# Causal attention of a macaron block: fp32r high and low halves in zero-padded lane tiles, later groups projected inside the attention, maxima over up to 1024 keys

## The chip, the cores and the metric

The kernel runs as one program on the 8 cores of one Trainium2 chip, with no traffic between them. Each core computes the 256 output tokens that it owns, and the tokens before them on which these depend. The metric is the device time of the slowest core, in microseconds (us).

## The reference

Six residual steps are applied to x, of shape (2, 1024, 128). The change touches only the second, a causal attention of 16 heads of 8 dimensions; the layer norms, mixtures, window attentions and the encoder attention around it stay as they are.

```python
def _L0_attn_ref(x, W_attn, b_attn, W_proj, b_proj):
    qkv = x @ W_attn + b_attn
    q, k, v = jnp.split(qkv, 3, axis=-1)          # each to (B, 16, L, 8)
    scores = jnp.einsum('bhqd,bhkd->bhqk', q, k) / jnp.sqrt(jnp.float32(Hd))
    scores = jnp.where(causal[None, None], scores, -jnp.inf)
    probs = jax.nn.softmax(scores.astype(jnp.float32), axis=-1)
    o = jnp.einsum('bhqk,bhkd->bhqd', probs, v)
    return o.transpose(0, 2, 1, 3).reshape(B, L, D) @ W_proj + b_proj
...
x = x + 0.5 * _L0_ffn_ref(_layernorm(x, axis=-1), ...)
x = x + _L0_attn_ref(_layernorm(x, axis=-1), ...)
x = x + 0.5 * _L0_ffn_ref(_layernorm(x, axis=-1), ...)
x = x + 0.5 * _L1_ffn_ref(x, ...)
x = x + _L1_attn_ref(x, ...)
x = x + 0.5 * _L1_ffn_ref(x, ...)
```

## The kernel before

The program is a row of phases. Between two phases all engines meet, and GpSimd clears the semaphores of an earlier one. The causal attention is `causal_block`, with the tags `a1...`: `feature_norm` (a1n) normalises 1024 tokens, `causal_qkv` (a1q) projects them, `narrow_attention` (a1x) attends, `project` (a1z) adds the output. The encoder attention (b1) uses the same `narrow_attention`.

Sixteen heads are four groups of four lanes, one lane a head. The last 512 tokens are queries, all 1024 are keys. `causal_qkv` makes keys and queries in fp32 on TensorE (L1350), then VectorE and ScalarE cut each into three bf16 pieces (`cut_parts`, L1289, L1279, L1299). SyncE writes the pieces to DRAM (L1222) and reads them back (L1235, L1247) as `k_slot` and `q_slot`, whose 72 rows hold all nine products of pieces, for one group at a time. Nothing in a1x can start before the first of these loads lands.

`narrow_attention` makes two passes over the scores. In the first, an item `("max", g, qt, lane, k0, width)` is one product of 128 queries with up to 512 keys into one of three PSUM banks (L1711), plus a mask product where the piece ends at the diagonal (L1715), and VectorE reduces it to maxima (L1861). When a group's 32 items are reduced, seven small VectorE instructions make its negative maxima in three bf16 pieces, the item `("turn", g)` turns them on TensorE (L1753), and a DMA puts them under the queries (L1619), so that the second pass gives scores less their maximum. In the second pass a unit (g, kt) is 128 keys against the queries from `lo` on: `scores(u, pair)` makes two lanes in a two-bank tile (L1783), ScalarE takes one exp for both (L1897), GpSimd clears the square on the diagonal (L1673), and `values(u)` multiplies all four lanes by v in fp32 (L1797). Per group, kt 0 to 4 are 512 queries wide, then 384, 256 and 128. Items `sum` (L1758) and `inverse` (L1763) finish a group.

One list, `order`, sets TensorE's order, and VectorE takes the items in the same order. `due(u)` says how many first-pass items stand ahead of unit u. 53 items come ahead of unit 0, and in those each product has a second one with zeros before it (L1709), which is there to keep TensorE busy. The rest is spread over units 0 to 18 by their width. `scores(u + 1, ...)` stands ahead of `values(u)`, so ScalarE has the next unit's scores while TensorE multiplies values.

## Time and profile before

| what | value |
|---|---|
| median of 3 runs | 856.59 us (855.00 to 865.67) |
| the profiled execution's own time | 855.37 us |
| its span on the slowest core, core 4 | 853.7 us |
| spans of the 8 cores | 839.1 to 853.7 us |
| mean granted TensorE clock of core 4 | 0.882 of full speed |
| TensorE busy | 689.2 us, 81% of the span |
| VectorE busy | 533.0 us, 62% |
| ScalarE busy | 353.7 us, 41% |
| GpSimd busy | 209.8 us, 25% |

The profile is one execution, on its slowest core. Times inside it are counted from the span's start. The span leaves out 1.67 us of the execution's time. The shares are means over many phases, so the stretch from 122 to 279 us, where the causal attention lies, is read by itself. L numbers are lines of the kernel before; a matmul's duration runs from its start to its modelled end and overlaps the next, so the pitch (start to start) is what it costs when they follow each other.

### The profile page before, as it was taken

How to read it: one execution, taken by the hardware profiler on the slowest of the kernel's cores; microseconds unless marked ns; L12 is line 12 of the kernel's file. 1: busy time of each engine (PE TensorE's matmuls, PEld its weight loads, DVE VectorE, ACT ScalarE, POOL GpSimd, SP SyncE). 2: the span in 40 equal slices, each digit the busy share in tenths (PEclk: the TensorE clock that was granted, in tenths of full speed). 3: DMA queues.
4: the chain of work that ended last, by engine and by line, in shares of the span. 5: the costliest groups of instructions: out<-in, count | busy, mean ns of one | idle time of the engine just before them, and what ended most of it. 6: DMA issues, size and time to landing. Idle time of an engine off the chain costs nothing. (4 is left out here: it accounts for less than half of the span.)

```text
span 853.7 us, 11417 instructions; the slowest of 8 cores (839.1 to 853.7 us)
## 1 busy us (share of the span) xinstructions
PE 689.2 (81%) x3611; PEld 445.5 (52%) x3619; DVE 533.0 (62%) x1182; ACT 353.7 (41%) x737; POOL 209.8 (25%) x261
## 2 busy tenths in 40 slices
PE   7799983789988799675797799719999977678788
PEld 5577762233333578463345798402244266544687
DVE  2599965688831259467983688439884133665276
ACT  3344543025546245223472455330355712255355
POOL 1465503001111114179702354001000000600033
PEclk9899998789989699787898999759999975779899
DMA  3423003111000021315300664322210002100183
GB/s 86 138 87 111 1 25 97 48 43 31 15 1 1 1 75 38 128 38 148 112 1 1 140 119 88 101 59 44 78 47 2 20 0 100 42 24 1 24 97 87
DMA packets 39411, 49.05 MB, mean 57 GB/s; under 512 B 13487, under 2 KB 30063, under 8 KB 38967
## 3 DMA queue, kind: packets, MB, share of 16 engines
q1 hardware_dynamic: 39351, 48.32, 22.9%
q8 instruction: 29, 0.48, 0.2%
q14 instruction: 31, 0.25, 0.1%
HBM read 44.28 MB, written 2.45 MB: 55 GB/s over the span
## 5 line engine op out<-in xcount | busy, mean ns | idle before, releaser
L1861 DVE TENSOR_REDUCE a1x_maxima<-a1x_bank 128x1 f32<-128x512 f32 (+3 forms) x128 | 68.4, 584 | 22.9 <-PE a1x_bank L1711 16.0
L1897 ACT ACTIVATE a1x_probs<-a1x_e_bank 128x1024 f32<-128x1024 f32 (+3 forms) x64 | 52.1, 864 | 69.2 <-PE a1x_e_bank L1783 68.8
L1861 DVE TENSOR_REDUCE b1x_maxima<-b1x_bank 128x1 f32<-128x512 f32 x96 | 60.0, 681 | 19.5 <-PE b1x_bank L1711 19.1
L1897 ACT ACTIVATE b1x_probs<-b1x_e_bank 128x1024 f32<-128x1024 f32 x48 | 46.4, 1022 | 60.4 <-PE b1x_e_bank L1783 60.4
L1711 PE MATMUL a1x_bank<-a1a_k_slot,a1a_q_slot 72*128 72x512 bf16 (+3 forms) x128 | 44.0, 367 | 13.6 <-DMA a1a_q_slot<-scratch_causal_q_parts 11.9
L1711 PE MATMUL b1x_bank<-b1a_k_slot,b1a_q_slot 72*128 72x512 bf16 x96 | 37.4, 403 | 18.8 <-DMA b1a_q_slot<-scratch_enc_q_parts 18.4
L1673 POOL TENSOR_SCALAR_AFFINE_SELECT a1x_probs<-a1x_probs 128x256 f32<-128x256 f32 x32 | 12.9, 406 | 110.0 <-ACT a1x_probs L1897 109.6
L683 ACT ACTIVATE f1e_high<-f1e_hidden 128x512 fp32r<-128x512 f32 x36 | 22.8, 633 | 38.2 <-DVE f1e_hidden L703 38.1
L316 ACT ACT_TABLE_LOAD x8 | 10.3, 1283 | 63.2 <-PEq L59 63.2
L1783 PE MATMUL a1x_e_bank<-a1a_q_slot,a1a_k_slot 75*128 75x512 bf16 (+3 forms) x128 | 33.0, 353 | 1.9 <-ACT a1x_probs L1897 1.6
L136 POOL TENSOR_TENSOR g_w_low<-g_w_raw,g_w_high 128x384 fp32r<-128x384 f32 x32 | 32.4, 1011 | 2.6
L703 DVE TENSOR_TENSOR f1e_hidden<-f1e_hidden,f1e_share 128x512 f32<-128x512 f32 x36 | 30.2, 838 | 2.8 <-DMA f1e_share<-scratch_combine 2.5
L1797 PE MATMUL a1x_o_bank<-a1x_probs,a1a_v_aug 128*32 128x512 f32 (+3 forms) x256 | 29.8, 538 | 1.0 <-POOL a1x_probs L1673 0.6
L696 DVE TENSOR_TENSOR f1e_hidden<-f1e_gate_up,f1e_gated 128x512 f32<-128x512 f32 x36 | 24.6, 683 | 7.3 <-ACT f1e_gated L672 7.3
L605 DVE TENSOR_TENSOR f1e_low<-f1e_hidden,f1e_high 128x512 fp32r<-128x512 f32 x27 | 27.1, 1005 | 3.1 <-ACT f1e_high L683 0.7
L644 PE MATMUL f1e_gate_up<-f_h_high,f_w_high 128*128 128x512 f32 x72 | 28.3, 394 | 0.0
L644 PE MATMUL f1e_gate_up<-f_h_high,f_w_low 128*128 128x512 f32 x72 | 28.1, 390 | 0.0
L644 PE MATMUL f1e_gate_up<-f_h_low,f_w_high 128*128 128x512 f32 x72 | 28.1, 390 | 0.0
L1783 PE MATMUL b1x_e_bank<-b1a_q_slot,b1a_k_slot 75*128 75x512 bf16 x96 | 27.0, 381 | 0.8 <-ACT b1x_probs L1897 0.5
L1709 PEld LDWEIGHTS b1x_bank<-zero_bf 128*128 128x128 bf16 x52 | 5.5, 105 | 40.5 <-DVE b1x_maxima L1861 20.5
L1797 PE MATMUL b1x_o_bank<-b1x_probs,b1a_v_aug 128*32 128x512 f32 x192 | 25.6, 605 | 0.7 <-ACT b1x_probs L1897 0.7
L238 POOL MEMSET b1f_eps_col<- 128x2 f32 x1 | 0.1, 99 | 104.7 <-SPq L59 104.7
(595 smaller groups left out, 1939.4 us busy)
## 6 DMA issues: line engine op xcount, KB each, us to landing
g_w_raw<-in_win_experts SPq DMA_DIRECT2D x32, 192.0 KB, 2.4
g1e_share<-scratch_combine SPq DMA_DIRECT2D x32, 192.0 KB, 3.9
f1e_share<-scratch_combine SPq DMA_DIRECT2D x9, 512.0 KB, 4.4
g2e_share<-scratch_combine SPq DMA_DIRECT2D x32, 128.0 KB, 3.5
f_w_raw<-in_moe_w SPq DMA_DIRECT2D x9, 384.0 KB, 4.5
a1a_k_slot<-scratch_causal_k_parts SPq DMA_DIRECT2D x12, 192.0 KB
f2e_share<-scratch_combine SPq DMA_DIRECT2D x9, 256.0 KB, 4.3
b1x_window<-scratch_bias_table SPq DMA_DIRECT2D x6, 320.0 KB, 3.9
```

The lines of the kernel that those rows point to most:

```text
L136: pool.tensor_tensor(self.low[:, k, :], raw, self.high[:, k, :], ALU.subtract).then_inc(self.low_done, 1)
L605: engine.tensor_tensor(low[s][:], hidden[s][:], high[s][:], ALU.subtract).then_inc(low_done[by_pool[j]], 1)
L644: mm = pe.matmul(gate_up[j % BANKS][:, which, 0:C], a[:, k, at], b[:, chunk(n, C)], start=(part == 0), stop=(part == 2))
L683: act.activation(high[j % SLOTS][:], hidden[j % SLOTS][:], ACT.Copy).then_inc(high_done, 1)
L696: dve.tensor_tensor(hidden[s][:], gate_up[j % BANKS][:, 1, 0:C], gated[s][:], ALU.mult).then_inc(product_done, 1)
L703: dve.tensor_tensor(hidden[s][:], hidden[s][:], share[k % SHARES][:, chunk(n, C)], ALU.mult).then_inc(hidden_done, 1)
L1673: pool.affine_select(square, square, [[0, 2], [1, 128]], ALU.is_ge, 0.0, base=0, channel_multiplier=-1).then_inc(cleared, 1)
L1711: mm = pe.matmul(into[:, 0:width], q_slot[s][0:PRODUCTS, lane, chunk(qt, 128)], k_slot[s][0:PRODUCTS, lanes.head(lane), k0:k0 + width], st ...
L1783: mm = pe.matmul(e_bank[pair][:, a, 0:width], k_slot[s][0:ROWS, lanes.head(lane), chunk(kt, 128)], q_slot[s][0:ROWS, lane, lo:], start=Tru ...
L1797: mm = pe.matmul(o_bank[32 * lane:32 * lane + 32, lo:], v_aug[:, head, kt, :], probs[u % 2][:, lane, 0:width], start=first, stop=u == last ...
L1861: dve.tensor_reduce(maxima[:, k0 // NC, col:col + 1], from_bank[:, 0:width], AX, ALU.max).then_inc(taken, 1)
L1897: act.activation(probs[u % 2][:, 2 * pair:2 * pair + 2, 0:width], e_bank[pair][:, :, 0:width], ACT.Exp, scale=scale).then_inc(exp_done, 1)
```

## The change

Lines of the changed kernel are named L2122 and the like; the two numberings are different.

- **Keys and queries.** `Rows` takes the place of `Narrow`. The weights are laid out on the host so that one product gives a group's 128 rows: 32 a lane, with the 8 dimensions three times, two rows that are 1 for the keys, and zeros. ScalarE reads each accumulator twice (`cut`), and one subtraction leaves the fp32r high half in some rows and the low half in the others. `q_slot[g]` holds the four lanes of a group together; `k_pad[s][lane]` is a tile of 128 rows in which only the lane's 32 are not zero, so a product with 128 rows picks out one lane. Nothing goes through DRAM.
- **Where they are made.** `causal_qkv` makes group 0 only. The nine projections of groups 1 to 3 stand between the first items of the attention (`project`), GpSimd subtracts, and SyncE copies the keys to their padded tiles inside SBUF. There are three sets of padded tiles, zeroed by GpSimd in a1n, by VectorE in a1q and by GpSimd in a1x.
- **First pass.** An item is 128 queries against all their 640 to 1024 keys in one of two double banks, so there are 64 reductions in place of 128. The products with zeros are gone. A turn is four fp32 transposes (L2140), and VectorE adds them to `q_slot` (L2203).
- **Second pass.** Scores and exps go lane by lane through three banks, `probs` has three buffers, and the diagonal is masked by a product on TensorE (L2169) where GpSimd cleared it.
- **Order.** 18 maxima and one turn stand ahead of unit 0 (53 items before), the rest up to unit 22: two an unit at most, but 6, 8 and 9 in the units 6, 14 and 22, since a group's turn must stand ahead of its first scores.

The first items on TensorE, before (zero products between the items, one bank each):

```order
L1709 MATMUL a1x_bank<-zero_bf 128x512
L1711 MATMUL a1x_bank<-a1a_k_slot,a1a_q_slot 128x512
L1709 MATMUL a1x_bank<-zero_bf 128x128
L1711 MATMUL a1x_bank<-a1a_k_slot,a1a_q_slot 128x128
L1715 MATMUL a1x_bank<-a1x_mask,a1x_ident_bf 128x128
```

and now (`a1a_k_pad_0` is lane 0 of the padded tiles, L2110 a projection of a later group):

```order
L2122 MATMUL a1x_bank<-a1a_k_pad_1,a1a_q_slot 128x512
L2122 MATMUL a1x_bank<-a1a_k_pad_1,a1a_q_slot 128x128
L2125 MATMUL a1x_bank<-a1a_mask,a1a_ident_bf 128x128
L2110 MATMUL a1x_e_bank<-h,a1c_attn_qk_w 128x512
L2122 MATMUL a1x_bank<-a1a_k_pad_2,a1a_q_slot 128x512
L2122 MATMUL a1x_bank<-a1a_k_pad_2,a1a_q_slot 128x128
L2125 MATMUL a1x_bank<-a1a_mask,a1a_ident_bf 128x128
L2110 MATMUL a1x_e_bank<-h,a1c_attn_qk_w 128x512
```

The products with zeros are gone, and a fp32 projection stands after each of nine items.

TensorE around the last group's turn, before (units 18 and 19, each first-pass item one product and its mask):

```order
L1711 MATMUL a1x_bank<-a1a_k_slot,a1a_q_slot 128x512
L1715 MATMUL a1x_bank<-a1x_mask,a1x_ident_bf 128x128
L1797 MATMUL a1x_o_bank<-a1x_probs,a1a_v_aug 32x512 x4
L1753 MATMUL a1x_bank<-a1x_ident_bf,a1x_max_parts 48x128
L1763 MATMUL a1x_bank<-ident,a1x_inverse_wide 128x128 x4
L1783 MATMUL a1x_e_bank<-a1a_q_slot,a1a_k_slot 128x512 x4
```

and now (units 22 and 23; L2179 is `values`, L2166 `scores`):

```order
L2179 MATMUL a1x_o_bank<-a1x_probs,a1a_v_aug 32x256 x4
L2166 MATMUL a1x_e_bank<-a1a_q_slot,a1a_k_pad_3 128x128
L2169 MATMUL a1x_e_bank<-a1a_mask,a1a_ident_bf 128x128
L2122 MATMUL a1x_bank<-a1a_k_pad_3,a1a_q_slot 128x512
L2122 MATMUL a1x_bank<-a1a_k_pad_3,a1a_q_slot 128x384
L2125 MATMUL a1x_bank<-a1a_mask,a1a_ident_bf 128x128
L2122 MATMUL a1x_bank<-a1a_k_pad_0,a1a_q_slot 128x512 x2
L2125 MATMUL a1x_bank<-a1a_mask,a1a_ident_bf 128x128
```

The turn has moved from unit 18 to the end of unit 22, directly ahead of the first scores of group 3, and six of the nine items of that unit stand behind its `values`.

The diff, cut to its core. First the padded tiles and the projection of group 0:

```diff
+class Rows:
...
+    def __init__(self, phase, early):
+        self.early = early
+        self.q_slot = [phase.sb(f"q_slot{g}", [128, NC], F32R) for g in range(GROUPS)]
+        self.k_pad = [[phase.sb(f"k_pad{s}_{lane}", [128, L], F32R) for lane in range(LANES)]
+                      for s in range(PADS)]
+        self.v_aug = phase.sb("v_aug", [128, NH, K_TILES, 32])
+        self.neg_wide = phase.sb("neg_wide", [128, Q_TILES, LANES, LANE])
...
+    def prepare_first(self, pool):
+        for pad in self.k_pad[0]:
+            pool.memset(pad[:].bitcast(F32), 0.0).then_inc(self.set, 1)
+        pool.wait_ge(self.set, LANES)
...
+    def cut(self, act, acc, m, g, part, high, cut_done):
+        kind = self.early["causal_kind"]
+        act.activation(part, acc, ACT.Identity, bias=self.kind_bias[:, 0, m, g:g + 1],
+                       scale=kind[:, m, 0:1]).then_inc(cut_done, 1)
+        act.activation(high, acc, ACT.Identity, bias=self.kind_bias[:, 1, m, g:g + 1],
+                       scale=kind[:, m, 1:2]).then_inc(cut_done, 1)
...
+        def key_rows(engine, i, lane, done):
+            at, rows_at = items[i][1], lane_rows(lane)
+            engine.tensor_tensor(rows.k_pad[0][lane][rows_at, at:at + NC], part[i][rows_at, :],
+                                 high[i][rows_at, :].bitcast(F32), ALU.subtract).then_inc(done, 1)
...
+            for i in range(2):
+                pool.wait_ge(cut_done, 2 * i + 2)
+                key_rows(pool, i, LANES - 1, rows_done_by_pool)
+                pool.wait_ge(rows_done_by_pool, i + 1)
...
+            early.wait(pe)
+            for i, (m, at) in enumerate(items):
+                start = at if m else CTX - NEAR
+                pe.matmul(acc[i][:], early["attn_qk_w"][:, m, 0, :], h[:, start:start + NC], start=True,
+                          stop=True).then_inc(acc_done, 1)
...
+        def _(dve):
+            for pad in rows.k_pad[1]:
+                dve.memset(pad[:].bitcast(F32), 0.0).then_inc(zeroed, 1)
+            early.wait(dve)
...
+            for i in range(2):
+                dve.wait_ge(cut_done, 2 * i + 2)
+                for lane in range(BY_VECTOR):
+                    key_rows(dve, i, lane, rows_done)
+            dve.wait_ge(cut_done, 2 * N)
+            dve.tensor_tensor(rows.q_slot[0][:], part[2][:], high[2][:].bitcast(F32), ALU.subtract
+                              ).then_inc(rows_done, 1)
```

Then the attention itself, which is a new function:

```diff
+    tiles = [(g, m, at) for g in range(1, groups) for m, at in ((1, 0), (1, NC), (0, 0))]
+    NT = len(tiles)
...
+    firsts = [("max", g, qt, lane) for g in range(groups) for qt in range(Q_TILES) for lane in range(LANES)]
+    per_group = Q_TILES * LANES
+    BEHIND = 2
+    for g in reversed(range(groups)):
+        firsts.insert(min((g + 1) * per_group + BEHIND, len(firsts)), ("turn", g))
+    NF = len(firsts)
+    lead = firsts.index(("turn", 0)) + 1
+    def due(u):
+        share = lead + (NF - lead) * u / (NU - 2 * K_TILES / 3)
+        need = firsts.index(("turn", units[min(u + 1, NU - 1)][0])) + 1
+        return NF if u >= NU else min(NF, max(need, round(share)))
+    dues = [due(u) for u in range(NU + 1)]
+    later = {}
+    for g in range(groups):
+        later.setdefault(min(last_unit[g] + 2, NU), []).append(("sum", g))
+        later.setdefault(min(last_unit[g] + 3, NU), []).append(("inverse", g))
+    order = []
+    for j, item in enumerate(firsts[:dues[0]]):
+        order.append(("item", item))
+        if 1 <= j <= NT:
+            order.append(("project", j - 1))
+    order += [("scores", 0, lane) for lane in range(SCORES)]
+    for u in range(NU):
+        share = firsts[dues[u]:dues[u + 1]]
+        ahead = [("scores", u + 1, lane) for lane in range(LANES)] if u + 1 < NU else []
+        first = [("scores", 0, LANES - 1)] if u == 0 else []
+        order += first + [("item", item) for item in share[0:1]] + ahead[0:1]
+        order += [("item", item) for item in share[1:2]] + ahead[1:3]
+        order += [("item", item) for item in share[2:3]]
+        order += [("values", u)] + ahead[3:4]
+        order += [("item", item) for item in share[3:] + later.get(u, [])]
+    order += [("item", item) for item in later[NU]]
+    items = [step[1] for step in order if step[0] == "item"]
+    place = {item: m for m, item in enumerate(items)}
...
+            for g in range(1, groups):
+                sp.wait_ge(rows_done, 3 * (g - 1) + 2)
+                if g == 2:
+                    sp.wait_ge(zeroed, LANES)
+                if g >= PADS:
+                    sp.wait_ge(e_done, LANES * (last_unit[g - PADS] + 1))
+                for lane in range(LANES):
+                    at = lane_rows(lane)
+                    sp.dma_start(k_pad[g % PADS][lane][at, :].bitcast(F32), k_rows[g - 1][at, :].bitcast(F32)
+                                 ).then_inc(pads_loaded[g], 16)
...
+        def _(pool):
+            for k, (g, m, at) in enumerate(tiles):
+                into = k_rows[g - 1] if m else q_slot[g]
+                pool.wait_ge(cut_done, 2 * k + 2)
+                pool.tensor_tensor(into[:, at:at + NC], part[k % CUTS], high[k % CUTS], ALU.subtract
+                                   ).then_inc(rows_done, 1)
+                if k == 2:
+                    for pad in k_pad[2]:
+                        pool.memset(pad[:].bitcast(F32), 0.0).then_inc(zeroed, 1)
...
+            def project(k):
+                g, m, at = tiles[k]
+                if k >= SCORES:
+                    pe.wait_ge(cut_done, 2 * (k - SCORES) + 2)
+                start = at if m else CTX - NEAR
+                pe.matmul(e_bank[k % SCORES][:], early["attn_qk_w"][:, m, g, :], h[:, start:start + NC],
+                          start=True, stop=True).then_inc(projected, 1)
...
+                into = bank[place[item] % BANKS]
+                if place[item] == first_item[g] and g >= 1:
+                    pe.wait_ge(pads_loaded[g], 16 * LANES)
+                    pe.wait_ge(rows_done, 3 * g)
+                for k0 in range(0, keys(qt), NC):
+                    width = min(NC, keys(qt) - k0)
+                    diagonal = k0 + width == keys(qt)
+                    mm = pe.matmul(into[:, k0:k0 + width], q_slot[g][:, chunk(qt, 128)],
+                                   k_pad[g % PADS][lane][:, k0:k0 + width], start=True, stop=not diagonal)
+                    if diagonal:
+                        mm = pe.matmul(into[:, k0 + width - 128:k0 + width], rows.ident_bf[:], rows.mask[:, 0, :],
+                                       start=False, stop=True)
+                return mm
...
+            def scores(u, lane):
+                g, kt, lo, width = units[u]
+                k = LANES * u + lane
+                if k == 0:
+                    pe.wait_ge(cut_done, 2 * NT)
+                if lane == 0 and (u == 0 or units[u - 1][0] != g):
+                    pe.wait_ge(taken, place["turn", g] + 1)
+                if k >= SCORES:
+                    pe.wait_ge(exp_done, k - SCORES + 1)
+                into = e_bank[k % SCORES]
+                diagonal = kt * 128 >= q_at
+                mm = pe.matmul(into[:, 0:width], k_pad[g % PADS][lane][:, chunk(kt, 128)], q_slot[g][:, lo:],
+                               start=True, stop=not diagonal)
+                if diagonal:
+                    mm = pe.matmul(into[:, 0:128], rows.ident_bf[:], rows.mask[:, 1, :], start=False, stop=True)
+                mm.then_inc(e_done, 1)
...
+                if kind == "turn":
+                    dve.tensor_tensor(q_slot[g][:], from_bank[:, 0:NC], q_slot[g][:].bitcast(F32), ALU.add
+                                      ).then_inc(taken, 1)
...
+                    _, _, qt, lane = item
+                    dve.tensor_reduce(neg[:, s, qt, lane:lane + 1], from_bank[:, 0:keys(qt)], AX, ALU.max,
+                                      negate=True).then_inc(taken, 1)
+                if kind == "max" and m == last_item[g]:
+                    dve.wait_ge(taken, m + 1)
+                    if g >= 1:
+                        dve.wait_ge(done, place["turn", g - 1] + 1)
+                    dve.tensor_copy(neg_wide[:, :, :, TERMS].bitcast(F32R), neg[:, s, :, :]).then_inc(cut, 1)
+                    dve.wait_ge(cut, g + 1)
+                    dve.tensor_tensor(neg_wide[:, :, :, TERMS + 1], neg[:, s, :, :], neg_wide[:, :, :, TERMS],
+                                      ALU.subtract).then_inc(neg_done, 1)
```

## Rows read from the trace of the kernel before

**Rows 1.** Busy time and granted clock (PEclk) by stage, core 4

```profile
133.10:148.00 14.90, 5.60 (x22) 3.71 (x22) 8.70 (x17) 5.55 (x9) 2.71 (x2) 0.78 0.52 128
148.00:154.70 6.70, 0.03 (x1) 0.16 (x3) 0.00 (x0) 1.28 (x1) 0.53 (x2) 0.50 0.46 126
154.70:184.60 29.90, 27.25 (x126) 11.15 (x128) 26.82 (x58) 0.00 (x0) 0.00 (x0) 0.82 0.14 39
184.60:242.10 57.50, 54.58 (x375) 20.95 (x373) 47.66 (x103) 34.75 (x42) 6.50 (x16) 1.00 0.07 18
```

**Rows 2.** Timeline of a1n and a1q: start us, us, engine, line

```profile
130.02 2.66 POOL L1195 MEMSET a1a_v_aug<- 128x3072 f32 x1
...
133.18 2.81 PE L1350 MATMUL a1q_acc<-h,a1c_attn_qk_w 128*128 128x512 f32 x6 [2.73 <-PEq L59]
...
134.59 1.90 POOL L1339 TENSOR_TENSOR a1q_tile_bias<-a1c_attn_v_b,valid 128x1024 f32<-128x1024 f32 x1 [1.91 <-issue]
...
137.62 1.28 DVE L1299 TENSOR_TENSOR a1q_rest<-a1q_rest,a1q_k_parts 128x512 f32<-128x512 f32 x2
...
140.80 2.68 DVE L1369 SCALAR_TENSOR_TENSOR a1a_v_aug<-a1q_v_acc,valid,a1q_tile_bias 128x128 f32<-128x128 f32 x8
...
145.03 2.24 SPq L1247 DMA_DIRECT2D a1a_q_slot<-scratch_causal_q_parts  x3
```

**Rows 3.** The reductions by form, and four in a row on the timeline

```profile
L1861 DVE TENSOR_REDUCE a1x_maxima<-a1x_bank 128x1 f32<-128x512 f32 x80 | 51.0, 683 | 16.7 <-PE a1x_bank L1711 16.0 <-PE a1x_bank L1715 0.5
...
L1861 DVE TENSOR_REDUCE a1x_maxima<-a1x_bank 128x1 f32<-128x128 f32 x16 | 4.1, 285 | 0.6 <-PE a1x_bank L1715 0.5
...
192.57 2.49 DVE L1861 TENSOR_REDUCE a1x_maxima<-a1x_bank 128x1 f32<-128x512 f32 x4 [0.17 <-PE a1x_bank L1715]
```

**Rows 4.** Busy time and granted clock in four stretches of a1x

```profile
154.70:158.50 3.80, 3.80 (x13) 1.58 (x12) 2.67 (x4) 0.00 (x0) 0.00 (x0) 0.50 0.20 78
...
175.40:182.30 6.90, 6.75 (x30) 3.46 (x31) 5.46 (x12) 0.00 (x0) 0.00 (x0) 0.52 0.39 93
242.10:243.80 1.70, 0.00 (x0) 0.00 (x0) 1.20 (x7) 0.00 (x0) 0.00 (x0) 1.00 0.02 5
243.90:249.60 5.70, 5.70 (x21) 2.53 (x21) 0.97 (x2) 1.94 (x2) 0.81 (x2) 0.50 0.01 2
```

**Rows 5.** TensorE from one values step to the next, group 0

```profile
191.09 1.06 PE L1797 MATMUL a1x_o_bank<-a1x_probs,a1a_v_aug 128*32 128x512 f32 x8
192.08 0.39 PE L1711 MATMUL a1x_bank<-a1a_k_slot,a1a_q_slot 72*128 72x512 bf16 x1
192.31 0.22 PE L1715 MATMUL a1x_bank<-a1x_mask,a1x_ident_bf 128*128 128x128 bf16 x1
192.37 0.38 PE L1711 MATMUL a1x_bank<-a1a_k_slot,a1a_q_slot 72*128 72x512 bf16 x1
...
194.16 1.07 PE L1797 MATMUL a1x_o_bank<-a1x_probs,a1a_v_aug 128*32 128x512 f32 x8
```

**Rows 6.** Weight loads by tile (ns min/median/max), and products of 256 and 128 columns

```profile
L1711 PEld LDWEIGHTS a1x_bank<-a1a_k_slot,a1a_q_slot x128: 95/98/181, 154.3 to 240.4; 72*128 72x128 bf16 x128
L644 PEld LDWEIGHTS g2e_gate_up<-g_h_high,g_w_high x64: 186/192/331, 806.6 to 846.5; 128*128 128x128 f32 x64
...
838.20 0.28 PE L644 MATMUL g2e_gate_up<-g_h_high,g_w_high 128*128 128x256 f32 x1
838.32 0.28 PE L644 MATMUL g2e_gate_up<-g_h_low,g_w_high 128*128 128x256 f32 x1
...
425.63 1.09 PE L928 MATMUL g1a_turned<-ident,g1a_probs 128*128 128x128 f32 x8
```

**Rows 7.** GpSimd subtraction of 128x512 into fp32r, all engines' groups

```profile
L548 POOL TENSOR_TENSOR f_h_low<-h,f_h_high 128x512 fp32r<-128x512 f32 x3 | 3.8, 1267 | 0.2
```

**Rows 8.** VectorE and ScalarE on 512 columns of PSUM

```profile
L1845 DVE TENSOR_TENSOR a1c_att<-a1x_bank,a1x_o_sb 128x512 f32<-128x512 f32 x4 | 2.8, 688 | 6.0 <-PE a1x_bank L1763 6.0
...
L1910 ACT ACTIVATE a1x_o_sb<-a1x_o_bank 128x512 f32<-128x512 f32 x4 | 2.4, 602 | 1.2 <-PE a1x_o_bank L1797 1.2
```

315 lines of the change are left out of this document (242 added, 73 removed).

## The prediction

> **What bounds the kernel now.** I read the table by stage first, since the shares of the whole span mix phases with different limits. From 133.1 to 148.0 us [rows 1] no engine is busy throughout, and from 148.0 to 154.7 us none works at all, while the DMA share is 0.46: the keys and queries go out to DRAM and come back, and the attention waits for them. From 154.7 to 184.6 us VectorE is busy 26.8 of 29.9 us and ScalarE not at all: 53 items of the first pass ahead of unit 0, paced by reductions. From 184.6 to 242.1 us TensorE is busy 54.6 of 57.5 us: the second pass, with the rest of the first between, is TensorE's. The timeline says so too: from 191.09 to 194.16 us it has no gap, one `values` step of 0.99, four scores of 0.23, four items of 0.23 and four masks of 0.06, together 3.07 [rows 5]. So a gain or loss ahead of unit 0 counts in full, and after it each column on TensorE counts.
>
> **Removed: the way through DRAM.** Before, the first product starts at 154.7 us [rows 1]. After, the last work of a1q is on VectorE. The projections end as before (six passes of 0.43, two a product) [rows 2]. ScalarE's first cut waits for four small GpSimd instructions, where the bias stood at 134.6; with them and two reads of 0.60 [rows 8] the first pair is cut at 136.8, an estimate. VectorE then has seven subtractions at 0.64 and the eight value instructions in 2.68 [rows 2], which ends at 144.0. Its four memsets of 1024 columns lie ahead, from 133.2 on, and are hidden as long as they take under 3.6 us. GpSimd's memset goes at 0.87 ns a column [rows 2], which is 3.6 us, and at VectorE's 1.04 ns of a reduction they would take 4.3 and cost 0.7. GpSimd's four memsets in a1n, 3.6 us by the same row, fit into its wait there, with nothing to spare. A phase change took about 1.3 us with its start-up (the last DMA issue ends at 147.3, the next stage begins at 148.0 [rows 1, 2]). First product: 145.3 us, **9.4 us earlier**. The twelve copies of keys are 128 KB each, issued in the stretch with nothing else in SyncE's queue, and those of group 1 can start when two tiles are cut, some 7 us in, and are wanted by item 16, some 20 us in: hidden, unless four copies took over 10 us.
>
> **The stretch ahead of unit 0.** A reduction costs (683 - 285) / 384 = 1.04 ns a column, and four of 512 columns in a row take 2.49, so 0.60 each and 0.07 fixed [rows 3]. Widths of 640, 768, 896 and 1024 then cost 0.74, 0.87, 1.00 and 1.13. That merging pairs saves only 64 times 0.07, 4.5 us of VectorE in all, and where TensorE is the bound it saves nothing. On TensorE an item is 0.35 to 0.48 at full clock, a projection 0.87. The first ten items with nine projections are 4.0 + 7.8 = 11.9, and 1.9 more, since the first 3.8 us run at the 1.2 GHz level as they did after the last idle stretch [rows 4]: 13.8, paced by TensorE. From the tenth item on VectorE paces: 7 reductions, 7.5, less 0.9 that overlaps the last projection and with 0.4 until the eleventh product is there; two small instructions in place of seven, 0.4; two reductions of 640, 1.5; the wait for the transposes, 0.4; the addition, 0.69 [rows 8]. That is **24 us**, where 29.9 stood. GpSimd's nine subtractions of 1.27 [rows 7] and four memsets take 15 us, and end before the first exp of unit 1 wants their buffers. So the first scores come at 169.3 us in place of 184.6: **15.3 us gained**.
>
> **Given back in the second pass.** All in TensorE time, as that is the bound.
> - Fewer items were done ahead: 14592 columns of 53248, where the 53 had done 20992. 6400 columns at 0.23 per 512 [rows 5], with the masks of six items: **+3.2**.
> - The diagonal mask moves from GpSimd to TensorE: 64 products of 128 columns. The pitch of one is 0.06 [rows 5]: +4.0. Behind each of these and of the 46 masks of the first pass now comes a load of four-byte weights, which is 187 ns long where the bf16 load is 96 [rows 6]. Behind 256 columns it is hidden (pitch 0.12), and eight fp32 transposes of 128 columns take 1.09, a pitch of 0.135 [rows 6]; were that the pace, 142 short products would cost 0.07 more each, 9.9. I take **+6** of 4.0 to 13.9, nearer the low end, as many of them stand where TensorE waits anyway. The GpSimd clears leave with their waits, **-2** with the coarse pairs of exps; from 0 to -6 is possible, as TensorE is idle for 2.9 of the 57.5 us [rows 1] and the modelled ends of its products may hide as much again, an estimate.
> - ScalarE takes four exps of 512 in place of two of 1024. At 0.60 each [rows 8] that is 2.4 a unit, under the 3.07 of TensorE: nothing where items lie between, at most 0.3 a unit in the last group's five wide units.
> - Three turns of four transposes, 0.54 each in place of one product: **+1.2**.
> - The bunching. A turn is now just ahead of its group's first scores. Unit 14 holds reductions of 1.00, 4 times 1.13 and 2 times 0.74, 7.0 in sum, then 0.4 for the maxima, 0.4 for the transposes, 0.7 for the addition and 0.3 of latency: 8.8 us, in which TensorE has work for 5.6. Unit 6 likewise 6.6 against 4.4, unit 22 10.6 against 6.4. Sum 9.6; the wait that stood before the last turn, 1.7 us from 242.1 to 243.8 [rows 4], is part of this from now on: **+7.7**. VectorE waits for nothing else, and behind its waits for a turn only that group's reductions are queued.
> - The clock. After that same wait TensorE ran 5.7 us at the 1.2 GHz level, and so it did for 6.9 us from 175.4 [rows 4], after the first turn. One such stretch costs 2.9 us where TensorE is the bound. The one in the last turn stays. There are now three more turns with TensorE half idle ahead of them; I count one: **+2.9**, of 0 to 8.6.
>
> Sum: 3.2 + 6 - 2 + 1.2 + 7.7 + 2.9 = 19.0 lost, 15.3 gained: 3.7 us slower than the execution profiled, 859.1. Its own time is 855.4, 1.2 under the median of the runs: **860 us**.
>
> On the weight load the Trainium skill has a rule against this change. "TensorE: Matmul & The Clock Gate", section "Weight-path perf modes", says that the fast weight load is on for 128 weights whose type is not FP32. The two loads of rows 6, 187 and 96 ns, agree with it for fp32r. By the rule the high end would hold for each short product, and the sum would be 868.
>
> **The rivals.**
> - *The gain stays.* The bunches are covered, because in the units ahead of them TensorE has few items and VectorE runs early, and the short products stay at 0.06. For it: the six units ahead of each bunch have at most two items each. Against it: `order` lets VectorE run ahead by two banks only. Left are 3.2 + 4.0 - 4 + 1.2 + 2 = 6.4 lost against 15.3 gained: 848.
> - *Faster by over 2%.* The same, and a unit takes 0.3 less, since with exps by lane TensorE never waits for ScalarE: 32 units, 9 us, 839. Against it: TensorE's 3.07 in rows 5 has no wait in it.
> - *Slower by over 2%.* The clock falls ahead of each of the four turns, 5.7 us more than I count, and the short products take the pace of the transposes, 7.9 more; together 874. If products of fewer than 256 columns in fp32r, which no row shows, went at fp32's pace (0.21 for 128), 32 of them add 2.6: 876. [...] The Trainium skill, same page, section "Part 4: PE-mode transpose", says that transposes do not count as activity for the clock; by that rule this rival's clock is the likely one, and it alone gives 866. The trace does not separate that, since at both falls of rows 4 TensorE also stood idle.
> - *It doesn't do what it says.* The projections hold the start up, because each waits for ScalarE's two reads (1.2 a tile against TensorE's 1.3): the first scores come at 175, and the time is 866. This lies in the forecast's range.
>
> **How the numbers follow.** The forecast, with the fourth rival in it, has 0.50 (853 to 868), the gain that stays 0.22 (843 to 852), faster by over 2% 0.11, slower 0.17. Two per cent, 17 us, is about what a measurement of this kernel tells from no change, so the borders are 839.5 and 873.7. Faster than 839.5: 0.13 with the edge of the second case. Slower than 873.7: 0.17. Same: 0.70. A range from 843 to 875 leaves out some 0.12 below and 0.08 to 0.10 above.
>
> **What would show it.** In the profile after: the first product of a1x near 145, first exp near 170; ScalarE idle for 5 us and more at the end of units 6, 14 and 22; the granted clock 0.5 for some us after one or more turns; masks at a pitch over 0.06; the last `values` some 107 us after the first scores. Wrong would make it: a full unit well under 2.8 us, no idle ScalarE at the turns, or a start later than 150.

## The result, and the profile after

| | before | after |
|---|---|---|
| median of the runs, us | 856.59 | 869.77 |
| ratio, 95% interval | | 1.0132, 1.0080 to 1.0185 |
| profiled execution, us | 855.4 | 867.1 |
| its span, slowest core, us | 853.7 (core 4) | 865.3 (core 7) |

The change makes the kernel slower by 1.3%, where I had predicted 0.4% (860 us). Some executions of either kernel run one die at a lower clock and take longer; the ratios leave them out, and where single cores of a profile show the same, the median of the eight cores stands beside the mean. Where the time went is seen from four marks on TensorE: the first projection of keys, the first product of the attention, the first scores, the start of the last `values`. Means of the eight cores, in us, read from each core's timeline:

| stretch | before | after | difference |
|---|---|---|---|
| first projection to first product of a1x | 22.6 | 14.6 | -8.0 |
| first product of a1x to first scores | 30.7 | 24.4 | -6.3 |
| first scores to last `values` | 85.6 | 117.4 | +31.8 |
| sum | 139.0 | 156.4 | +17.4 |
| last `values` to the end of the span | 575.5 | 572.7 | -2.8 |

The diff does not touch what the last line holds; in the other runs below it is 572 to 577 too, and single cores lie between 568 and 584. It is scatter, and it is why stages are compared below wherever they can be, and times of the whole only as ratios over several runs.

The windows of the three stretches on the slowest core answer to [rows 1] (columns: us, busy time with count for each engine, granted clock, DMA share, GB/s):

```profile
133.20:147.80 14.60, 5.78 (x22) 3.88 (x22) 12.74 (x19) 4.12 (x6) 8.41 (x10) 0.80 0.00 0
147.80:172.30 24.50, 20.72 (x76) 11.25 (x77) 18.41 (x21) 13.66 (x19) 14.85 (x13) 0.91 0.19 43
172.30:289.70 117.40, 107.74 (x638) 55.54 (x639) 52.76 (x67) 61.50 (x131) 0.00 (x0) 0.93 0.02 6
```

The DMA share of the start is gone. The second pass is 117.4 us long, and TensorE is busy for 107.7 of them: more work, some of it at the lower clock, and 9.7 us of idle time. Before, on core 5, it was busy for 78.2 of 85.1 us, with 7.0 idle.

Timeline of the stage a1q, answering to [rows 2] (start, duration, engine, line, names, forms; in brackets what it waited for):

```profile
133.50 0.91 DVE L1958 MEMSET a1a_k_pad<- 128x1024 f32 x1 [1.95 <-PEq L59]
...
136.69 0.78 ACT L1880 ACTIVATE a1q_part<-a1q_acc,a1a_kind_bias,a1c_causal_kind 128x512 f32<-128x512 f32 x1
136.72 0.91 DVE L1958 MEMSET a1a_k_pad<- 128x1024 f32 x1 [0.16 <-issue]
137.24 3.73 POOL L1910 TENSOR_TENSOR a1a_k_pad<-a1q_part,a1q_high 32x512 fp32r<-32x512 f32 x2
...
137.55 6.20 DVE L1910 TENSOR_TENSOR a1a_k_pad<-a1q_part,a1q_high 32x512 fp32r<-32x512 f32 x6
...
143.78 0.69 DVE L1974 TENSOR_TENSOR a1a_q_slot<-a1q_part,a1q_high 128x512 fp32r<-128x512 f32 x1
144.38 2.86 DVE L1963 SCALAR_TENSOR_TENSOR a1a_v_aug<-a1q_v_acc,valid,a1q_tile_bias 128x128 f32<-128x128 f32 x8
```

The four memsets on VectorE have a pitch of 1.07 and end at 137.6, 0.8 after the first pair of cuts. The six subtractions of keys then take 1.04 each, and GpSimd's two take 1.87 each in the same time, where the prediction had 0.64.

The reductions by width, answering to [rows 3] (count, then busy time and mean ns of one), and the weight loads, answering to [rows 6]:

```profile
L2166 PEld LDWEIGHTS a1x_e_bank<-a1a_q_slot,a1a_k_pad 128*128 128x128 f32 x128 | 25.6, 211 | 33.6 <-ACT a1x_probs L2259 25.8 <-issue 4.0 <-DVE a1a_q_slot L2203 3.2
...
L2122 PEld LDWEIGHTS a1x_bank<-a1a_k_pad,a1a_q_slot 128*128 128x128 f32 x92 | 15.2, 198 | 5.0 <-DVE a1x_neg L2222 3.9 <-DVE a1c_att L2219 0.2 <-DVEq L2217 0.2
...
L2222 DVE TENSOR_REDUCE a1x_neg<-a1x_bank 128x1 f32<-128x1024 f32 x12 | 14.0, 1216 | 1.0 <-PE a1x_bank L2125 0.9
L2222 DVE TENSOR_REDUCE a1x_neg<-a1x_bank 128x1 f32<-128x896 f32 x12 | 12.7, 1087 | 8.7 <-PE a1x_bank L2125 8.7
...
L2222 DVE TENSOR_REDUCE a1x_neg<-a1x_bank 128x1 f32<-128x640 f32 x10 | 8.0, 818 | 8.8 <-PE a1x_bank L2125 8.8
...
L2169 PEld LDWEIGHTS a1x_e_bank<-a1a_mask,a1a_ident_bf 128*128 128x128 bf16 x64 | 6.1, 96 | 4.6 <-issue 1.8
```

Columns cost what they cost before (398 ns for 384 columns more), and a load of four-byte weights is 211 ns long in the mean where one of bf16 is 96. Next a full unit of the second pass without a gap, answering to [rows 5]. From here on TensorE's rows alone are shown:

```profile
179.69 1.06 PE L2179 MATMUL a1x_o_bank<-a1x_probs,a1a_v_aug 128*32 128x512 f32 x8
180.69 0.50 PE L2166 MATMUL a1x_e_bank<-a1a_q_slot,a1a_k_pad 128*128 128x512 f32 x1
181.03 0.51 PE L2122 MATMUL a1x_bank<-a1a_k_pad,a1a_q_slot 128*128 128x512 f32 x2
181.38 0.23 PE L2125 MATMUL a1x_bank<-a1a_mask,a1a_ident_bf 128*128 128x128 bf16 x1
181.42 0.48 PE L2166 MATMUL a1x_e_bank<-a1a_q_slot,a1a_k_pad 128*128 128x512 f32 x1
181.74 0.51 PE L2122 MATMUL a1x_bank<-a1a_k_pad,a1a_q_slot 128*128 128x512 f32 x2
...
182.77 0.64 PE L2179 MATMUL a1x_o_bank<-a1x_probs,a1a_v_aug 128*32 128x512 f32 x4
```

From `values` to `values` it is 3.08 us, for four scores and two items of 768 columns. Read the starts: the score behind `values` starts at 180.69 and the item behind it at 181.03, a pitch of 0.34 where 0.23 stood before. The mask starts at 181.38, the score at 181.42, but the item behind that score only at 181.74, 0.36 behind the mask. Before, a mask and the 512 columns behind it took 0.28 (192.31 to 192.59).

Last, the bunches and the clock, answering to [rows 4]; the first row is the end of unit 14 and its turn, the fourth that of unit 22:

```profile
229.00:234.00 5.00, 3.17 (x13) 1.99 (x11) 3.16 (x6) 0.35 (x1) 0.00 (x0) 0.66 0.00 0
234.00:237.50 3.50, 3.45 (x17) 1.38 (x20) 0.00 (x0) 3.18 (x7) 0.00 (x0) 0.50 0.00 0
237.50:241.00 3.50, 3.50 (x12) 1.14 (x12) 0.00 (x0) 1.51 (x4) 0.00 (x0) 0.53 0.00 0
...
258.00:267.00 9.00, 5.70 (x33) 3.07 (x32) 8.06 (x10) 0.64 (x3) 0.00 (x0) 1.00 0.00 0
267.00:269.50 2.50, 1.72 (x9) 0.80 (x11) 0.69 (x1) 0.77 (x2) 0.00 (x0) 0.73 0.03 7
269.50:272.00 2.50, 2.45 (x12) 1.09 (x12) 0.00 (x0) 2.18 (x5) 0.00 (x0) 0.59 0.00 0
```

ScalarE's timeline has the two longest waits of the stretch (the idle time is in brackets, with what ended it):

```profile
233.65 1.09 ACT L2259 ACTIVATE a1x_probs<-a1x_e_bank 128x512 f32<-128x512 f32 x2 [6.69 <-PE a1x_e_bank L2166]
...
268.73 1.08 ACT L2259 ACTIVATE a1x_probs<-a1x_e_bank 128x512 f32<-128x512 f32 x2 [8.63 <-PE a1x_e_bank L2166]
```

ScalarE stands idle for 6.7 and 8.6 us ahead of the first scores of groups 2 and 3, and VectorE is busy for 8.06 of the 9.0 us of the fourth window, in which TensorE has 5.7. On this core the granted clock falls to 0.50 at 230.6, when TensorE has waited again and again for reductions in unit 14, and stays there for 10.2 us (the 0.66, 0.50 and 0.53 of the first three windows); around turn 3 it is at 0.50 for 3.4 us, and behind turn 1 it stays at 1.00. A third fall, of 3.4 us, comes at turn 0, just behind the first scores. ScalarE's wait at the end of unit 6 is 3.45 us, short of the 5 that the prediction named.

The cores of this one execution differ, and this prices the clock. On cores 4 and 5 it stays at 1.00 around turn 2. Unit 14 and the two behind it, first on core 7 and then on core 4:

```profile
225.70:234.30 8.60, 6.23 (x30) 3.44 (x29) 6.33 (x9) 0.93 (x3) 0.00 (x0) 0.78 0.00 0
234.30:241.20 6.90, 6.85 (x25) 2.52 (x24) 0.00 (x0) 4.58 (x10) 0.00 (x0) 0.53 0.00 0
```

```profile
224.00:231.50 7.50, 5.12 (x31) 2.82 (x29) 6.37 (x9) 0.55 (x2) 0.00 (x0) 1.00 0.00 0
231.50:236.90 5.40, 4.70 (x28) 1.75 (x27) 0.00 (x0) 4.85 (x11) 0.00 (x0) 1.00 0.00 0
```

From `values` to `values` unit 14 takes 8.66 us on core 7 and 7.51 on core 4, units 15 and 16 together 6.90 and 5.36: the 10.2 us at 0.50 cost 2.7. Cores 4 and 5, with more of the low clock around turn 3, need 115.8 for the stretch in place of 117.4; core 6, with falls at turns 0, 1 and 3, needs 120.2.

### The profile page after: what moved, and what is told of

Read it like the earlier page. It is cut to its first block and busy times, and to the rows that moved or that the text cites. A ratio compares the mean times of both kernels' runs of the same rounds, so it can differ in the third digit from the quotient of the medians.

```text
span 865.3 us, 11454 instructions; the slowest of 8 cores (855.9 to 865.3 us)
## 1 busy us (share of the span) xinstructions
PE 710.3 (82%) x3661; PEld 470.5 (54%) x3661; DVE 529.5 (61%) x1100; ACT 373.3 (43%) x816; POOL 221.3 (26%) x252
## 3 DMA queue, kind: packets, MB, share of 16 engines
HBM read 41.21 MB, written 1.27 MB: 49 GB/s over the span
## 5 line engine op out<-in xcount | busy, mean ns | idle before, releaser
L2259 ACT ACTIVATE a1x_probs<-a1x_e_bank 128x512 f32<-128x512 f32 (+3 forms) x128 | 60.1, 520 | 61.2 <-PE a1x_e_bank L2166 36.6
L2222 DVE TENSOR_REDUCE a1x_neg<-a1x_bank 128x1 f32<-128x640 f32 (+3 forms) x64 | 62.9, 1019 | 32.8 <-PE a1x_bank L2125 32.6
L2166 PE MATMUL a1x_e_bank<-a1a_q_slot,a1a_k_pad 128*128 128x512 f32 (+3 forms) x128 | 52.2, 467 | 4.3 <-DVE a1a_q_slot L2203 3.2
L2122 PE MATMUL a1x_bank<-a1a_k_pad,a1a_q_slot 128*128 128x512 f32 (+3 forms) x128 | 44.1, 429 | 6.1 <-DVE a1x_neg L2222 4.8
L2166 PEld LDWEIGHTS a1x_e_bank<-a1a_q_slot,a1a_k_pad 128*128 128x128 f32 x128 | 25.6, 211 | 33.6 <-ACT a1x_probs L2259 25.8
L1635 PE MATMUL b1x_bank<-zero_bf 128*128 128x512 bf16 x52 | 22.1, 425 | 17.9 <-DMA b1a_q_slot<-scratch_enc_q_parts 17.5
L2179 PE MATMUL a1x_o_bank<-a1x_probs,a1a_v_aug 128*32 128x512 f32 (+3 forms) x256 | 30.3, 547 | 0.4 <-ACT a1x_probs L2259 0.4
L2122 PEld LDWEIGHTS a1x_bank<-a1a_k_pad,a1a_q_slot 128*128 128x128 f32 x128 | 22.1, 202 | 14.3 <-DVE a1x_neg L2222 7.1
```

Of the source, the lines that this page charges most:

```text
L2122: mm = pe.matmul(into[:, k0:k0 + width], q_slot[g][:, chunk(qt, 128)], k_pad[g % PADS][lane][:, k0:k0 + width], start=True, stop=not diagonal)
L2166: mm = pe.matmul(into[:, 0:width], k_pad[g % PADS][lane][:, chunk(kt, 128)], q_slot[g][:, lo:], start=True, stop=not diagonal)
L2179: mm = pe.matmul(o_bank[32 * lane:32 * lane + 32, lo:], v_aug[:, g * LANES + lane, kt, :], probs[u % PROBS][:, lane, 0:width], start=first ...
L2222: dve.tensor_reduce(neg[:, s, qt, lane:lane + 1], from_bank[:, 0:keys(qt)], AX, ALU.max, negate=True).then_inc(taken, 1)
L2259: act.activation(probs[u % PROBS][:, lane, 0:width], e_bank[k % SCORES][:, 0:width], ACT.Exp, scale=scale).then_inc(exp_done, 1)
```

## Experiments

Ten kernels were run, all edits of the changed kernel, some on top of one another. The number to look at is the stretch from first scores to last `values`, as a mean of eight cores: 85.6 before, 117.4 after. Two theories stood against each other for the 12.8 us by which the prediction missed this stretch (19.0 predicted, 31.8 measured): bunching with the clock, and the weight loads behind short products. The clock falls at other turns in other runs, so a difference of two means can hold a microsecond or two of it; where that matters, cores with the same falls are compared.

**Spreading the items.**

```diff
-        share = lead + (NF - lead) * u / (NU - 2 * K_TILES / 3)
+        share = lead + (NF - lead) * u / (NU - 10)
```

> One number in the rule for the items is changed: the items of the first pass are spread over 22 units in place of 26.7, so that the units ahead of the turns hold 4, 3 and 2 items in place of 6, 8 and 9. Columns, products and exps stay the same. In the changed kernel the first scores to the start of the last values take 117.6 us on most cores (85.3 before). If the bunching costs what the prediction gave it (7.7 us) and the low clock that follows a bunch goes with it (2.9 or more), the stretch takes 107 to 110 us, ScalarE has no idle time of 5 us in it, and the ratio to the kernel before falls from 1.013 to about 1.002. If the loss is in the short products and the weight loads alone, TensorE is simply full and the stretch stays at 116 to 118. If VectorE is what holds every unit, the units with three reductions become longer and the stretch stays over 113.

Measured: 104.5 us, 12.9 less, and a ratio to the kernel before of 1.0004 (0.9973 to 1.0035). So one number in one line takes back the whole loss of the change. 104.5 lies below the 107 to 110 expected. On core 1:

```profile
205.00:223.00 18.00, 18.00 (x111) 9.23 (x110) 10.99 (x14) 10.18 (x20) 0.00 (x0) 1.00 0.00 1
223.00:241.00 18.00, 18.00 (x127) 10.10 (x125) 12.86 (x18) 11.56 (x25) 0.00 (x0) 1.00 0.00 1
```

TensorE has no gap from 205 to 241 us, units with three reductions among them, and VectorE is busy for 23.9 of these 36. The bunching is real, and the 12.9 us are more than the 10.6 that I had for it and for the clock together. On core 2 the only low clock in the stretch is the 3.4 us at turn 0, and it takes 103.3:

```profile
172.40:275.70 103.30, 99.69 (x638) 53.15 (x638) 52.88 (x67) 61.97 (x131) 0.00 (x0) 0.98 0.03 6
```

**Leaving out the masks.**

```diff
-                mm = pe.matmul(into[:, 0:width], ..., start=True, stop=not diagonal)
-                if diagonal:
-                    mm = pe.matmul(into[:, 0:128], rows.ident_bf[:], rows.mask[:, 1, :], start=False, stop=True)
+                mm = pe.matmul(into[:, 0:width], ..., start=True, stop=True)
...
+ (the same for rows.mask[:, 0, :] in first_pass)
```

The attention then sees later tokens too, so this prices the masks and is no kernel to use.

> Leaves out the causal mask in both passes: the 110 short products of 128 columns that add the mask (46 in the first pass, 64 in the second) are gone, everything else stays. If each costs 0.06 us and exposes 0.07 us of the four-byte weight load behind it, the stretch from first scores to last values (117.6 us) loses up to 14 us, less what lies where TensorE waits anyway: 104 to 107 us. If a mask costs its 0.06 alone, it loses 6 us or less: 111 to 113 us. If the bunches ahead of the turns and the clock carry the whole loss, it stays over 115.

Measured: 109.8, 7.6 less, 0.069 for each of the 110. That lies between the two, as masks in a bunch seem to cost little: unit 14, ahead of turn 2, takes 8.05 us here and 8.66 with masks, and unit 22 11.04 and 10.60. All four hold some time at the lower clock, and not the same, so this shows it only roughly. In a full unit with two masks, 3.08 becomes 2.82: 0.13 each, of which 0.06 are the mask's own, with all operands still fp32r. So 0.07 us of the four-byte load are exposed behind a mask, as the prediction had them at its high end.

**Two-byte keys and queries.**

```diff
-        self.q_slot = [phase.sb(f"q_slot{g}", [128, NC], F32R) for g in range(GROUPS)]
-        self.k_pad = [[phase.sb(f"k_pad{s}_{lane}", [128, L], F32R) ...
+        self.q_slot = [phase.sb(f"q_slot{g}", [128, NC], BF16) for g in range(GROUPS)]
+        self.k_pad = [[phase.sb(f"k_pad{s}_{lane}", [128, L], BF16) ...
...
-        k_rows = [p.sb(f"k_rows{g}", [128, L], F32R) for g in range(1, groups)]
+        k_rows = [p.sb(f"k_rows{g}", [128, L], BF16) for g in range(1, groups)]
```

> Keys and queries are kept as bf16 in place of fp32r (so the scores are those of rounded operands); masks, items, order and counts of products stay. Their weight loads should take 96 us/1000 in place of 187 and hide behind products of 128 columns and behind the values. If exposed four-byte loads are what was mis-sized (0.07 us behind each of 110 masks, 0.11 behind the values of 32 units), the stretch from first scores to last values goes from 117.6 to 106 to 108 us and the product behind a mask or the values has a pitch of 0.23. If the masks' own time, the bunching and the clock carry the loss, it stays over 114. Subtractions, the addition and the memsets write two-byte words, which may take the start of the scores some 1 us earlier.

(The first figure there is meant as 96 ns.) Measured: 105.4, 12.0 less, with masks, items and their order as they were. A full unit takes 2.73 us, and its rows show where the 0.35 go:

```profile
180.57 1.07 PE L2179 MATMUL a1x_o_bank<-a1x_probs,a1a_v_aug 128*32 128x512 f32 x8
181.57 0.39 PE L2166 MATMUL a1x_e_bank<-a1a_q_slot,a1a_k_pad 128*128 128x512 bf16 x1
181.80 0.49 PE L2122 MATMUL a1x_bank<-a1a_k_pad,a1a_q_slot 128*128 128x512 bf16 x2
182.12 0.22 PE L2125 MATMUL a1x_bank<-a1a_mask,a1a_ident_bf 128*128 128x128 bf16 x1
182.18 0.38 PE L2166 MATMUL a1x_e_bank<-a1a_q_slot,a1a_k_pad 128*128 128x512 bf16 x1
182.39 0.49 PE L2122 MATMUL a1x_bank<-a1a_k_pad,a1a_q_slot 128*128 128x512 bf16 x2
```

Score behind `values` to item: 0.23, where 0.34 stood. Mask to the item behind the next score: 0.27, where 0.36 stood. The loads of that type are 0.10 us long, by the same view as above:

```profile
L2166 PEld LDWEIGHTS a1x_e_bank<-a1a_q_slot,a1a_k_pad 128*128 128x128 bf16 x126 | 11.8, 100 | 37.8 <-ACT a1x_probs L2259 29.5 <-DVE a1a_q_slot L2203 3.2 <-issue 1.8
```

So two-byte operands save 0.09 behind each mask and 0.11 behind `values`. 110 times 0.09 and 32 times 0.11 are 13.4, of which some lie in waits.

Two things are in the 12.0 beside the loads. The first is the clock: here it stays at 1.00 around turn 2 on five of the eight cores, where it cost 2.7 us after the change, and is low for longer around turn 3. At the same clock the two-byte operands give about 10, as the last experiment shows. The second is the price of the columns, since the edit changes the type of both operands. The 768 columns of an item take 0.35 us in fp32r (181.03 to 181.38 above) and 0.32 in bf16 (181.80 to 182.12). The stretch has 91904 columns, so at most 3.6 us are theirs, an estimate. At least 6 are then the loads'; no run takes the two apart in full.

**Keeping TensorE busy in its waits.**

```diff
+            def filler(into, count):
+                for _ in range(count):
+                    pe.matmul(into[:, 0:NC], q_slot[0][:, 0:128], q_slot[0][:], start=True, stop=True)
...
+                if item in bunched and kind == "max":
+                    filler(into, 2)
...
                 elif kind == "turn":
+                    filler(into, 6)
                     pe.wait_ge(neg_done, g + 1)
```

> Adds products whose results are overwritten, where TensorE waits: six of 512 columns (fp32r) ahead of each of the four turns and two ahead of each item from the fourth of a unit on (15 items, in the bunches). If the low granted clock after the turns costs what the trace shows (about 7 us at the lower level after turn 2, 5 us part of the way down around turn 3, some 2 after turn 0), keeping TensorE busy holds the clock at 0.9 and over there, and the stretch from first scores to last values goes from 117.6 to 111 to 113 us. If the clock follows something else than TensorE's idle time there, it falls all the same, and the added products cost 0 to 3 us: 117 to 121 us.

> As the kernel kept warm, with fewer added products: one of 512 columns ahead of each bunched item, three ahead of the turns 1 to 3, none ahead of turn 0, so that they fit into the waits. With the larger number the granted clock stayed at 1.00 throughout and the units behind turn 2 took 2.74 and 2.62 us in place of 3.08 and 3.83, but the bunches grew by 2.8 us and the stretch stayed at 117.4. If the clock costs what those two units show, the stretch is 1.5 to 2 us shorter, 115.5. If the fillers are what makes the bunches longer even where they fit, it stays at 117. If the clock were worth the 5 to 6 us of a share of the 12.9 us that the spread gained, it would be 112.

Measured: 117.4 with two and six fillers (and first scores 2.2 us later), 117.0 with one and three (median of the cores 116.2; after the change mean and median are both 117.4). Windows of the first of them, to be held against the same stretches above (its unit 15 starts 1.0 us later):

```profile
229.00:234.00 5.00, 4.30 (x20) 3.08 (x20) 3.57 (x7) 0.00 (x0) 0.00 (x0) 1.00 0.00 0
234.00:237.50 3.50, 2.59 (x14) 1.20 (x14) 0.37 (x1) 2.48 (x6) 0.00 (x0) 1.00 0.00 0
237.50:241.00 3.50, 3.28 (x18) 1.18 (x21) 0.00 (x0) 2.96 (x7) 0.00 (x0) 1.00 0.02 5
...
267.00:269.50 2.50, 1.72 (x15) 1.05 (x15) 0.69 (x1) 0.47 (x1) 0.00 (x0) 1.00 0.00 0
```

The clock is 1.00 in all of them, so it follows TensorE's idle time. With fewer fillers it stays at 1.00 around turns 1 to 3 too, on all cores but core 1, where it fell at turn 3.

That the stretch is no shorter does not make the clock cheap: the fillers lengthen the bunches. With one filler an item, unit 6 takes 5.77 us where it took 5.03, and unit 14 8.48 where core 4 has 7.51 at the same clock: 1.7 us. 117.4 - (116.2 - 1.7) = 2.9 us are what the clock costs at turns 2 and 3, 2.7 of them at turn 2, as the cores above say. Of the 2.7, 1.15 lie in unit 14 and 1.5 in the two units behind it (3.07 and 3.83 become 2.74 and 2.61 in both kernels). These two do not double in time, since at the full clock such a unit waits for ScalarE's four exps of 0.60, and TensorE is busy for 2.59 of the 3.50 us of the second window.

A further 1.2 lie at turn 0, ahead of the first `values`, where the clock is low for 3.4 us. First scores to first `values` on core 7, after the change and then with the larger number of fillers:

```profile
172.30:176.60 4.30, 4.27 (x13) 2.71 (x13) 1.21 (x2) 2.78 (x6) 0.00 (x0) 0.60 0.02 4
```

```profile
172.20:175.30 3.10, 2.87 (x13) 1.84 (x13) 1.04 (x2) 2.59 (x6) 0.00 (x0) 1.00 0.02 5
```

So the clock costs 4.1 us of the stretch on most cores. Without the 2.9 of turns 2 and 3 it would take 114.5; the spread, on the core with the same single fall at turn 0, takes 103.3. The bunching itself is 11.2.

**GpSimd clears in the second pass; no mask in the first.**

```diff
+            for u in diagonals:
+                for pair in range(2):
+                    pool.wait_ge(exp_done, LANES * u + 2 * pair + 2)
+                    square = probs[u % PROBS][:, 2 * pair:2 * pair + 2, 0:128]
+                    pool.affine_select(square, square, [[0, 2], [1, 128]], ALU.is_ge, 0.0, base=0, ...
...
+                if u in diagonals:
+                    pe.wait_ge(cleared, 2 * (diagonals.index(u) + 1))
```

On top of the spread, with the mask of the second pass gone from `scores`; the second kernel also has the first-pass half of the edit of leaving out the masks.

> The items spread over 22 units, and the diagonals of the second pass cleared by GpSimd in the probabilities (two lanes an instruction, 0.41 us in the kernel before), as before the change, in place of 64 mask products on TensorE. With the spread alone the stretch from first scores to last values took 104.5 us. A mask with the fp32r product behind it has a pitch of 0.36 us where a product without a mask has 0.23, so 64 of them are 8.3 us: if TensorE paces the second pass and the exposed weight load is real, the stretch falls to 96 to 98. If a mask costs only its 0.06, it falls by 4 to about 100. If the values of the 16 diagonal units then wait for the clear of their last lanes (0.41 and its hand-over, some 0.5 each), most of it is given back: 102 to 105.

> As the last, and the first pass has no mask either: its maxima are taken over all keys of the diagonal tile, masked ones too, which is still an upper bound of each query's scores, and the sum divides it out; what the attention gives stays the same but for rounding. Another 46 mask products behind unit 0 are gone, at 0.13 us each 6.0 us: the stretch from first scores to last values is 90 to 93 us where TensorE paces it, and the ratio to the kernel before about 0.985. If VectorE with its reductions of 0.82 to 1.13 us (three in some units) or ScalarE with 2.4 us a unit takes over as the bound, it stays at 94 to 97 us and the ratio at 0.99.

Measured for the clears on top of the spread: 102.4, only 2.1 less; ratio 1.0002 (0.9948 to 1.0055). The last of the three expected cases came. The narrow units of a group are not paced by TensorE but by the way from scores to exp, to the clear, to `values`: from unit 27 to unit 31 the starts of `values` lie 2.70, 2.48, 2.04 and 1.33 us apart with the spread alone, and 2.74, 2.59, 2.20 and 1.83 with clears. The last `values` of the spread alone, and behind it that of the version with clears:

```profile
277.63 0.43 PE L2179 MATMUL a1x_o_bank<-a1x_probs,a1a_v_aug 128*32 128x128 f32 x8 [0.37 <-ACT a1x_probs L2259]
```

```profile
272.34 0.43 PE L2186 MATMUL a1x_o_bank<-a1x_probs,a1a_v_aug 128*32 128x128 f32 x8 [0.93 <-POOL a1x_probs L2106]
```

TensorE waits there for GpSimd, 0.93 us, where it waited 0.37 for ScalarE. Without masks in the first pass too: 98.7 (median 98.0, against 102.3 with the masks), and a ratio of 0.9942 (0.9895 to 0.9990). That is 4.3 us less, where 6.0 were expected, and both expected stretches (90 to 93, and 94 to 97 with another engine as the bound) were too short, as they started from 96 to 98 for the clears.

**VectorE alone makes the keys.**

```diff
-        BY_VECTOR = LANES - 1
+        BY_VECTOR = LANES
...
-            for i in range(2):
-                pool.wait_ge(cut_done, 2 * i + 2)
-                key_rows(pool, i, LANES - 1, rows_done_by_pool)
```

> Of the changed kernel, only the subtractions of the keys of the first group are moved: VectorE makes all eight, where GpSimd made two of them beside it. In the trace VectorE's six took 1.04 us each while GpSimd's took 1.87, and the subtraction of the queries, with GpSimd idle, 0.69. If the two engines slow each other down, eight alone take 8 times 0.64 to 0.69, 5.1 to 5.5 us in place of 6.2, and the first product of the attention comes 0.7 to 1.1 us earlier (13.5 to 13.9 us behind the first projection, where it was 14.6). If 1.04 us is what such a subtraction of 32 rows costs, eight take 8.3 and the product comes 2.1 us later, at 16.7.

VectorE's timeline of the stage a1q:

```profile
139.27 5.71 DVE L1910 TENSOR_TENSOR a1a_k_pad<-a1q_part,a1q_high 32x512 fp32r<-32x512 f32 x8
...
145.01 0.69 DVE L1970 TENSOR_TENSOR a1a_q_slot<-a1q_part,a1q_high 128x512 fp32r<-128x512 f32 x1
```

Eight subtractions take 5.71 us, 0.71 each, less than six took beside GpSimd's two, and the first product comes 14.1 us behind the first projection where it was 14.6: 0.5 earlier, less than the 0.7 to 1.1 expected. The two engines do slow each other down: six at 1.04 and two at 1.87, together 6.2 us, against eight at 0.71.

**The last turn one unit later, and the two causes together.**

```diff
-        return NF if u >= NU else min(NF, max(need, round(share)))
+        return NF if u >= NU else max(need, min(NF - 1, round(share)))
```

This stands on top of the version free of masks, together with the keys made by VectorE.

> As the version free of masks, with two small moves: the last turn stands one unit behind the last item, and VectorE alone makes the keys of the first group (0.5 us earlier start in its own run). In the version free of masks TensorE waits 1.73 us for the maxima ahead of the last turn, with nothing else queued. If the unit between covers that wait, the stretch from first scores to last values goes from 98.0 to 96.0 to 96.5 us, first projection to last values from 136.5 to 134.5, and the ratio to the kernel before to 0.991 or 0.992. If the wait only moves to the scores of the last group, behind the addition of 0.69, the stretch stays at 97.3 to 98.

> Two edits that were run apart, together: the items spread over 22 units (117.4 to 104.5 us from first scores to last values) and keys and queries kept as bf16 (117.4 to 105.4; the scores are those of rounded operands). If bunching and exposed four-byte weight loads are separate losses, they add up: 117.4 - 12.9 - 12.0 = 92.5 us, or some 93 to 94 as the load is gone from more units at once; what then is left over the 85.2 of the kernel before is the 6400 columns, the masks' own time and the turns, 3.2 + 4.0 + 1.2 = 8.4, as the prediction had them. If the two are one loss seen twice (TensorE late in the bunches because of the loads), the stretch stays over 98.

Measured for the first: 96.1, first projection to last `values` 134.2 (before: 139.0), ratio 0.9915 (0.9888 to 0.9942), as expected. By these 0.9% it is faster than the kernel before. The step from unit 20 to unit 21, which held the wait for the last turn, goes from 4.55 to 2.59 us.

Measured for the second: 93.2, and 93.2 - 85.6 = 7.6 us are left over the kernel before. The two losses add up: 12.9 by the spread, and 11.3 more by the two-byte operands, where these alone gave 12.0. On cores 4, 6 and 7 the clock is at 1.00 throughout the stretch, which takes 92.3 there:

```profile
167.60:259.90 92.30, 84.85 (x628) 36.32 (x640) 52.55 (x67) 61.34 (x131) 0.00 (x0) 1.00 0.02 4
```

The spread alone takes 103.3 with the fall at turn 0, which lengthens the way to the first `values` by 1.1 (4.18 for 3.11), so 102.2 without: 9.9 us are what two-byte operands give at the same clock. And 92.3 less the 85.15 of the kernel before, on its six cores with the clock at 1.00, leaves 7.15.

## Why the prediction was right or wrong

The direction was right, the time lies in the range (843 to 875), and the mechanisms named were there; the size was a third of what came (0.4% of 1.3%), as two terms were too small. Term by term, for the stretch from first scores to last `values` on a core like most (85.15 before, 117.4 after; the means of all eight differ by 31.8):

| term | predicted | measured | by which run |
|---|---|---|---|
| bunching | +7.7 | +11.2 | spread, at the same clock |
| clock | +2.9 | +4.1: 2.7 at turn 2, 1.2 at turn 0, 0.2 at turn 3 | cores compared, fillers |
| weight loads behind short products, and behind `values` | +2.0 (the part of "+6" over a pitch of 0.06) | +9.9, of which up to 3.6 are the price of fp32r columns | two-byte operands, at the same clock |
| 6400 columns, 64 masks at 0.06, turns, less the clears | +6.4 | +7.15 | both edits together, clock at 1.00 |
| sum | +19.0 | +32.3 | |

- **The weight loads are the step that failed.** I wrote "nearer the low end, as many of them stand where TensorE waits anyway" and took +6 of 4.0 to 13.9. They stand where TensorE does not wait: with the bunches emptied it is busy for all of 205 to 241 us. The high end of this part, 0.07 behind each of 142 short products and 9.9 in all, is what was measured with the price of the columns in it. So the price was about right, and the share of it that counts was wrong. And the term left out one kind of product altogether: the load behind `values`, 0.11 times 32 units, since [rows 5] show a pitch of 0.23 there, but with bf16 weights. A price read from rows at one type does not carry over to another, as [rows 6] already said. The Trainium skill's rule, "TensorE: Matmul & The Clock Gate", section "Weight-path perf modes", that the fast weight load is not for FP32, agrees with the 211 and 100 ns above. Following it gave 868 in the prediction, nearest to what was measured, though with the bunching still too small.
- **The bunching** was seen at its places: unit 14 8.66 us against 8.8 predicted, unit 22 10.60 against 10.6, unit 6 5.03 against 6.6. That unit 14 came so close is luck, as 1.15 of it is the clock. The term's own numbers give 7.9 and not 7.7 (9.6 less 1.7). What was too small seems to be what the units were held against: I subtracted the work that TensorE has in such a unit at its new, full length, but the items there are also missing from the units behind (there are none in units 7 and 8, 15 to 17, 23 to 31), where ScalarE or the way through the banks paces at 2.6 to 2.8 us and TensorE idles. The spread gains there too. This reading rests on the unit times; no run takes the two parts of the 11.2 us apart.
- **The clock.** The price of one long fall was right: 2.7 us at turn 2 against 2.9. The count was not: a short fall at turn 0, which before lay ahead of the first scores (175.6 to 182.5), now lies behind them and costs 1.2. The fall that "stays" in the last turn was one of the slowest core: before, its stretch takes 87.8 us, where six of the eight cores have no fall in it and take 85.15. By the Trainium skill ("TensorE: Matmul & The Clock Gate", section "Part 4: PE-mode transpose") a transpose does not count as TensorE being busy in the same way, and a rival of the prediction took from it a fall at each of the four turns. No core shows that: with the same four transposes a turn, the clock stays at 1.00 around turn 1 on seven cores, around turn 2 on three, and with six fillers ahead of each turn around all of them.
- **The start**: 14.3 us gained on the mean of the cores, 15.3 predicted. The attention's first product comes at 146.4 on the core on which I worked it out, not at 145.3, the first scores at 170.6 and not 169.3. On core 7 the missing time is 0.8 for the memsets, which I had named as a possible 0.7, and 2.4 for the subtractions beside GpSimd, less a shorter change of phase. The stretch ahead of unit 0 was right, 24.4 us against 24.
- **The exps by lane** show no cost where TensorE paces, as predicted; where no items lie between, units take 2.6 to 2.8 us at the full clock and wait for them. No run takes this apart. **fp32r at few columns** was a rival's term and did not come: a score of 128 columns with its mask has a pitch of 0.19 in the units of 128, the length of the load.

```profile
287.37 0.30 PE L2166 MATMUL a1x_e_bank<-a1a_q_slot,a1a_k_pad 128*128 128x128 f32 x1
287.52 0.23 PE L2169 MATMUL a1x_e_bank<-a1a_mask,a1a_ident_bf 128*128 128x128 bf16 x1
287.56 0.30 PE L2166 MATMUL a1x_e_bank<-a1a_q_slot,a1a_k_pad 128*128 128x128 f32 x1
```

- **From the stages to the whole.** The stages lose 17.4 us, the ratio gives 11.3 (7 to 16). The rest of the program, 2.8 us shorter on the mean of the cores, covers part of it; the remaining 3 stay open, within what single cores differ by. So 860 is nearer to the time measured than its sum is to the stages (3.7 against 17.4), and that is luck.
- **What would have shown it wrong**: a full unit well under 2.8 us was to be the sign, and 3.08 came, so the sign stayed silent. The last `values` some 107 us after the first scores was the number of the forecast that spoke of the missing terms: 117.4 came.

## What to carry to other kernels

Ask behind each short product, and behind each product in narrow column tiles, what is loaded next: with weights of four bytes the load sets the pitch, and a mask of 128 columns then costs 0.13 us where its own columns are 0.06. When work of a slower engine is interleaved by a rule with a due time, print how much falls into each unit: waits that the rule builds at the ends of groups gave back 12.9 of the 14.3 us that were won ahead, and cost one number to mend. When the clock is in play, compare cores with the same falls before a difference is put down to an edit. A maximum that only keeps an exp in range needs no mask, as long as the masked scores are not so far above the others that all exps of a row vanish.

## What the runs showed of the hardware

- VectorE and GpSimd slow each other down when both subtract fp32 rows in SBUF: 1.04 and 1.87 us for 32x512 side by side, 0.71 for VectorE alone, and 1.27 for GpSimd with a 128x512 one in [rows 7].
- A row of memsets of 128x1024 fp32 on VectorE has a pitch of 1.07 us (0.91 each and 0.16 between), 1.04 ns a column, where GpSimd takes 0.87.
- A granted clock of 0.50 for 10.2 us around turn 2 cost 2.7 us, 1.5 of them in two units that ScalarE's exps hold at 2.6 to 2.75 us at the full clock. In one and the same execution it fell on five of the eight cores there and stayed at 1.00 on three.
- The 768 columns of an item take 0.35 us on TensorE in fp32r and 0.32 in bf16, behind the same neighbours.
